# Attention scores of a stacked GNN and FFN kernel: head products on 32 partitions of the array instead of padded keys

**Profile.** The page is one execution under the profiler, slowest core; times in us unless marked ns, Lnnn a source line. Parts: engine busy times, 40 slices in busy tenths (PEclk is TensorE's granted clock), DMA queues, the critical chain, the costliest instruction groups (busy, mean ns, idle before and its releaser), DMA issues.

```text
span 2029.1 us, 40100 instructions
## 1 busy us (share of the span) xinstructions
PE 1698.3 (84%) x12992; PEld 1179.4 (58%) x12992; DVE 1569.5 (77%) x4719; ACT 1082.8 (53%) x3060; POOL 479.4 (24%) x405
## 2 busy tenths in 40 slices
PE   5999999899999992037889988998998899889987
PEld 3666666666666662016656655665566566555653
DVE  6888888888888877845877787778777877787776
ACT  3777666666767772015554555465446544554451
POOL 2111111111111112032233223322322232233220
PEclk9999999999999996567999999999999999999998
DMA  2010001110000104010000000000000100000000
GB/s 63 32 31 31 31 31 36 36 52 31 31 31 31 31 11 138 1 34 22 27 26 20 16 31 26 10 26 31 26 10 26 31 26 10 26 26 31 11 6 16
DMA packets 59288, 58.96 MB, mean 29 GB/s; under 512 B 4960, under 2 KB 58216, under 8 KB 59000
## 3 DMA queue, kind: packets, MB, share of 16 engines
q1 hardware_dynamic: 59064, 58.05, 8.9%
q0 software_dynamic: 192, 0.52, 0.1%
HBM read 41.48 MB, written 17.07 MB: 29 GB/s over the span
## 4 chain that ended last, share of the span: by engine, by line
PE 46%; DVE 30%; issue 12%; ACT 9%; POOL 2%; DVEq 1%; DMA 1%; POOLq 0%; SPq 0%; ACTq 0%
PE big L993 7%; PE work L817 6%; PE big L863 6%; PE big L817 5%; DVE probs L1513 4%; PE turn L878 4%; ACT probs L606 4%; PE big L832 3%; PE work L896 3%; DVE acc L1551 3%; DVE masked L1266 2%; DVE hpre L1640 2%; PE turn L832 2%; DVE z L1222 2%; PE big L1091 2%
## 5 line engine op out<-in xcount | busy, mean ns | idle before, releaser
L1551 DVE SCALAR_TENSOR_TENSOR acc<-big,coef_low,acc 128x256 f32<-128x256 f32 x512 | 246.8, 482 | 96.1 <-PE big L993 85.2
L606 ACT ACTIVATE probs<-masked,negmax 128x256 f32<-128x256 f32 x512 | 253.3, 497 | 65.4 <-DVE negmax L1266 64.7
L483 POOL TENSOR_TENSOR rstd<-var,minus_half 128x2 f32<-128x2 f32 x128 | 91.4, 715 | 750.9 <-DVE var L1218 750.8
L863 PE MATMUL big<-kT,qT 128*128 128x512 f32 x512 | 246.2, 608 | 3.7 <-issue 1.3
L1266 DVE CUSTOM_DVE_ANT_0 masked<-big,mask_nm 128x256 f32<-128x256 f32 x512 | 186.4, 421 | 26.5 <-PE big L863 23.9
L817 PE MATMUL work<-xl,probsT 128*128 128x128 f32 (+1 forms) x1280 | 191.3, 304 | 2.4 <-ACT probsT L761 1.5
L1277 DVE SCALAR_TENSOR_TENSOR probsT_lo<-turn,probsT_hi 128x512 f16<-128x512 f32 x256 | 164.7, 685 | 34.7 <-ACT probsT_hi L647 32.9
L817 PEld LDWEIGHTS work<-xl,probsT 128*128 128x128 f32 x1280 | 174.9, 197 | 17.6 <-ACT probsT L761 4.1
L576 POOL TENSOR_TENSOR wide_masked<-wide,mask_ds 128x1024 f32<-128x1024 f32 x64 | 150.0, 2354 | 142.4 <-DVE negmax L1513 112.8
L606 ACT ACTIVATE probs<-probs,negmax 128x256 f32<-128x256 f32 x320 | 158.9, 498 | 36.5 <-DVE negmax L1513 34.9
L878 PEld LDWEIGHTS turn<-ident,probs 128*128 128x128 f32 x1024 | 113.2, 141 | 109.8 <-DVE probsT_lo L1277 65.0
(11 more groups left out here) (243 smaller groups left out, 3741.9 us busy)
## 6 DMA issues: line engine op xcount, KB each, us to landing
x_in<-in_x_dram SPq DMA_DIRECT2D x32, 256.0 KB, 2.9
adj_in<-in_adj_dram SPq DMA_DIRECT2D x32, 256.0 KB, 3.3
x_dram<-x SPq DMA_DIRECT2D x32, 256.0 KB, 2.2
x_in<-x_dram SPq DMA_DIRECT2D x32, 256.0 KB, 2.8
adj_in<-in_adj_t_dram SPq DMA_DIRECT2D x32, 256.0 KB, 3.2
out_dram<-acc SPq DMA_DIRECT2D x32, 256.0 KB, 2.1
ew_sb<-_ffn_expert_weights_dram SPq DMA_DIRECT2D x1, 2048.0 KB, 7.4
rw_sb<-in_L_ffn_experts_dram SPq DMA_DIRECT2D x2, 1024.0 KB, 11.4
```

Of the source, the lines that this page charges most:

```text
L606: ins = nc.scalar.activation(probs[g][:, j, :], source[:, j, :], ACT.Exp, bias=negmax[g][:, u, j:j + 1], scale=-1.0, accum_out=rowsum[g][: ...
L863: ins = nc.tensor.matmul(big[g][:, b, :], qT[g][:, c, t * P:t * P + P], kT[g][:, c, 2 * b:2 * b + 2, :], start=True, stop=True)
L1551: ins = nc.vector.scalar_tensor_tensor(out=acc[g][:, t, :], in0=bank[m % 2][:, b * D:b * D + D], scalar=coef_low[g][:, t, 2 * two + b:2 * ...
```

**Starting point.**

- Time, median of 3 runs: 2032.62 us (2031.17 to 2042.43)
- Span of the profiled execution: 2029.1 us (this is that execution's own time as the trace shows it)
- TensorE matmuls busy (PE): 1698.3 us, 84%
- VectorE busy (DVE): 1569.5 us, 77%
- ScalarE busy (ACT): 1082.8 us, 53%
- GpSimd busy (POOL): 479.4 us, 24%
- DMA: 29 GB/s over the span

**Computes.**

```python
def heads(t):                       # b=32, n=256, NH=8, DK=32
    return t.reshape(b, n, NH, DK).transpose(0, 2, 1, 3)
q = heads(x @ Wq)
k = heads(x @ Wk)
v = heads(x @ Wv)
scores = jnp.einsum('bhnd,bhmd->bhnm', q, k) / sqrt_dk
scores = jnp.where(adj.astype(bool)[:, None], scores, -jnp.inf)
attn = jax.nn.softmax(scores, axis=-1)
out = jnp.einsum('bhnm,bhmd->bhnd', attn, v)
...
x = x + _L0_gnn_ref(_layernorm(x, axis=-1), adj, L0_gnn_Wq, L0_gnn_Wk, L0_gnn_Wv, L0_gnn_Wo)
x = x + _L0_ffn_ref(_layernorm(x, axis=-1), L0_ffn_gate_w, L0_ffn_experts)
x = x + _L1_gnn_ref(adj, _layernorm(x, axis=-1), ...)
x = x + _L1_ffn_ref(_layernorm(x, axis=-1), ...)
```

**Patch.** The keys are kept once, without padding, by one copy of 128 partitions on ScalarE; VectorE's copies and the clearing of the padded tile are gone. A score product now covers one head: 32 partitions of queries against 32 partitions of keys, 256 columns. A unit has two heads and both node tiles where it had four heads and one node tile; the two heads of a unit alternate, and each has its own bank. The rest of a unit (mask tile, value products, order of the row sums) is indexed to match.

```diff
-        kT = pair("kT", [P, KD, HC, N])
+        kT = pair("kT", [P, KD, N])
...
-                for j in range(2):
-                    ins = nc.scalar.copy(kT[g][DK * j:DK * j + DK, :, j, :],
-                                         big4(g)[DK * j:DK * j + DK, KD:2 * KD, :])
-                ins.then_inc(k_kept_a[g].sem, 1)
+                nc.scalar.copy(kT[g][:, :, :], big4(g)[:, KD:2 * KD, :]).then_inc(k_kept[g].sem, 1)
...
                 def scores(k):
                     g, u = k % 2, k // 2
-                    t, c = u // KD, u % KD
...
-                    for b in range(2):
-                        ins = nc.tensor.matmul(big[g][:, b, :], qT[g][:, c, t * P:t * P + P],
-                                               kT[g][:, c, 2 * b:2 * b + 2, :], start=True, stop=True)
+                    for t in range(NT):
+                        for b in range(2):
+                            c, at = (2 * u + b) // HC, (2 * u + b) % HC * DK
+                            ins = nc.tensor.matmul(big[g][:, b, t * N:t * N + N],
+                                                   qT[g][at:at + DK, c, t * P:t * P + P], kT[g][at:at + DK, c, :],
+                                                   start=True, stop=True)
                     ins.then_inc(scores_made[g].sem, 1)
...
-                        at = (c * HC + j) * DK
+                        t, at = j % 2, (2 * u + j // 2) * DK
...
-                nc.vector.memset(kT[g][:, :, :, :], 0.0).then_inc(setup_step, 1)
...
-            def keep_k(s, g):
-                v.wait_ge(qk_made[g].sem, qk_made[g].now(s))
-                for j in range(2, HC):
-                    ins = nc.vector.tensor_copy(kT[g][DK * j:DK * j + DK, :, j, :],
-                                                big4(g)[DK * j:DK * j + DK, KD:2 * KD, :])
-                ins.then_inc(k_kept_v[g].sem, 1)
...
-                                                                 mask_nm[g][:, u // KD, :], -1.0, -2 * MASKED,
+                                                                 mask_nm[g][:, j % 2, :], -1.0, -2 * MASKED,
...
-                    link(nc.vector.reciprocal(rinv[g][:, :], rowsum[g][:, :]))
+                    link(nc.vector.reciprocal(rinv[g][:, :].rearrange("p (t h) -> p h t", t=NT),
+                                              rowsum[g][:, :].rearrange("p (h t) -> p h t", t=NT)))
...
-                if nxt is not None:
-                    keep_k(nxt, 0)
...
-                    keep_k(nxt, 1)
```

More of the change, by code:

```diff
@@ L289, in bass_gnn_ffn_stack @@
         var_ready, rstd_ready = events2("var_ready", 2), events2("rstd_ready", 2)
-        qk_made, v_made, q_kept, k_kept_a, k_kept_v, v_hi_kept, v_lo_kept = (events2(s) for s in (
-            "qk_made", "v_made", "q_kept", "k_kept_a", "k_kept_v", "v_hi_kept", "v_lo_kept"))
+        qk_made, v_made, q_kept, k_kept, v_hi_kept, v_lo_kept = (events2(s) for s in (
+            "qk_made", "v_made", "q_kept", "k_kept", "v_hi_kept", "v_lo_kept"))
         scores_made, max_ready, exp_done = (events2(s, 4) for s in ("scores_made", "max_ready", "exp_done"))
@@ L854, in scores @@
                     g, u = k % 2, k // 2
-                    t, c = u // KD, u % KD
                     if u == 0:
                         pe.wait_ge(q_kept[g].sem, q_kept[g].now(i))
-                        pe.wait_ge(k_kept_a[g].sem, k_kept_a[g].now(i))
-                        pe.wait_ge(k_kept_v[g].sem, k_kept_v[g].now(i))
+                        pe.wait_ge(k_kept[g].sem, k_kept[g].now(i))
                     else:
                         pe.wait_ge(max_ready[g].sem, max_ready[g].now(i, u))
-                    for b in range(2):
-                        ins = nc.tensor.matmul(big[g][:, b, :], qT[g][:, c, t * P:t * P + P],
-                                               kT[g][:, c, 2 * b:2 * b + 2, :], start=True, stop=True)
+                    for t in range(NT):
[4 more added lines that the diff above has]
+                                                   start=True, stop=True)
                     ins.then_inc(scores_made[g].sem, 1)
@@ L949, in _ @@
             pe.wait_ge(weights_in, 5 * 16)
-            pe.wait_ge(setup_step, 2 + 8)
+            pe.wait_ge(setup_step, 8)
             for g in range(2):
@@ L1195, in _ @@
             v.wait_ge(zeros_ready, 4)
-            v.wait_ge(setup_step, 2)
-            SETUP_STEPS = 2 + 8
+            SETUP_STEPS = 8
             class Links:
@@ L1338, in _ @@
                 nc.vector.tensor_scalar(hi[:, :, :], full[:, :, :], SPLIT, None, ALU.mult).then_inc(setup_step, 1)
-                v.wait_ge(setup_step, 2 + 2 * n + 1)
+                v.wait_ge(setup_step, 2 * n + 1)
                 nc.vector.scalar_tensor_tensor(out=lo[:, :, :], in0=full[:, :, :], scalar=SPLIT, in1=hi[:, :, :],
@@ L1342, in _ @@
             for g in range(2):
-                keep_k(0, g)
                 keep_v_lo(0, g)
```

**Effect.** Slower: a run takes 0.68% more time than it did.

The changed kernel takes 2046.73 us (median of 4 runs, 2046.42 to 2048.6), the kernel before 2032.07 us in the runs beside it. The ratio is 1.0068 with a 95% interval from 1.0052 to 1.0083, so the change makes the kernel slower by 0.7%.

What follows compares the result with a forecast made beforehand. The first loop's chain was taken to run through TensorE in mid-step, with VectorE and ScalarE hardly freer. Gains of 0.8, 0.8 and 0.3 make 1.9 us a step, 30 us over 16 steps: 2002 us, range 1972 to 2038.

Steps and rivals of the forecast that it cites:

- The scores get shorter, near 1.1 us for 1.81: First loop, a unit's scores on TensorE: neighbouring products of two heads run side by side, near 1.1 us for 1.81.
- five slots of 0.22 us: A unit's scores: one head's second record overlaps the next head's first, so eight slots of about 0.22 us become five.
- I take 0.7 us off TensorE per unit: First loop, each unit of 3.27 us on TensorE: shorter scores take 0.7 us off, little of which can be cashed.
- the rivals: No side-by-side products: 2052 us with a partition-changing cost, 2032 without; chances 0.11 for slower, 0.13 for within 0.5%.
- Changing between 32 and 128 partitions costs 0.2 us a unit: TensorE array, six units of each step: changing partitions costs 0.2 us a unit, 1.2 us a step, 19 us.
- the strongest way to a slower kernel: Products don't run side by side and changing partitions costs 0.2 us a unit: 2052 us; chance of slower 0.11.
- 1.9 us per step, 30 us: First loop: gains at first scores, middle and tail give 1.9 us per step, 30 us over 16 steps.
- the 0.8 us forecast for the first scores: Start of a step: the first scores stand alone on the chain at 1.97 us and give some 0.8 us.
- 0.8 for the middle: Middle of a step: VectorE and ScalarE take over at about 3.1 us; perhaps four units give 0.2 each, 0.8 us.
- 0.3 for the tail: Tail of a step, where TensorE is again busy: gives perhaps 0.3 us.
- the dropped key copies gave nothing there: Dropped key copies of 1.40 us end in a 1.93 us wait for TensorE and give nothing.

**Why the prediction was wrong.**

The main cause of the measured outcome is TensorE's clock. The kernel before ran its first loop at full clock. The change let the granted clock fall to half (1.2 of 2.4 GHz) some 3.4 to 5.1 us after the first scores of every step of that loop, for 13.7 or 17.1 us in all but the first and the last; its mean from 50 to 700 us went from 1.00 to 0.85. With sixteen unread products a step, placed where TensorE waits, the clock stayed at 1.00 and the same changed kernel took 2014.22 us instead of 2046.73. So the clock cost 32.5 us. Without that loss the change would have made the kernel faster by 0.9% (ratio 0.9907, 0.9889 to 0.9924; 2014.22 against 2033.31 us of the kernel before beside it), about 19 us. Nearly all of this lies in the first loop: from the start of its first step to that of its last the kernel before took 700.6 us, the changed one 714.3 and the one with the unread products 682.4, and from there to the end they took 1294.4, 1295.4 and 1295.9 us.

**"The scores get shorter, near 1.1 us for 1.81": right.** At full clock a unit's scores took 1.15 us at the start of a step and 1.06 in the middle of it. The reason given also holds, that products of two heads run side by side on different partitions: with both products on the same 32 partitions the scores took 1.92 us. The mechanism behind the number was drawn too narrowly. The forecast let a head start only behind the records issued before it, and counted five slots of 0.22 us. The trace has four, of two records each, and with the order of the products changed so that one head's come first, the scores still took 1.15 us; the two heads overlap whatever their order. The Trainium skill, in TensorEngine Tiling (Array Packing), section Key Properties, says that different tiles can load weights and multiply in parallel; 1.15 against 1.92 us agrees with that.

**"I take 0.7 us off TensorE per unit": the step that failed.** It was worked out at the clock of the kernel before, that clock was taken for given, and a loss of clock stands neither in the sum nor among the rivals. In a step of the changed kernel two units at half clock had 2.01 us of scores, 1.90 of turns and 0.64 of value products, 4.55 us in all, where the kernel before had 1.81, 0.87 and 0.59, together 3.27: TensorE had 1.28 us more per unit there, not 0.7 less. The turns were not touched by the change at all; from start to start they took 0.93 us in a unit of that step at full clock, and 1.76 at half clock. The steps lasted 47.28 and 48.29 us in turn, in the kernel before 46.71, and at full clock with the unread products 45.48. Over the fifteen steps from the first start to the last the loss was 714.3 - 682.4 = 31.9 us, 2.1 us a step; 16 steps give 34 us, close to the 32.5 measured.

**Why the clock fell.** At the start of a step no earlier unit is in flight, and TensorE can only wait for the first maxima and exponentials. Before, the long scores filled most of that wait: in the first 5 us of one step, read from its first scores, TensorE was busy for 4.91 us, and the clock stayed at 1.00. After, it was busy for 3.59 us of that stretch, and in the fourth microsecond the clock fell. With the unread products it was busy for all 5.00, and the clock stayed. Filling this wait removed the fall, so too little work there is the cause. But the unread products also used all 128 partitions, and plain idleness is not all of it. With eight unread products a step the clock from 50 to 700 us was 0.96 where they used 128 partitions and 0.94 where they used 32, at the same busy time; with 32 it fell within 6 us of the start in eight of the 16 steps, with 128 in none. In one of those eight TensorE had idled for only 0.11 us since the step began, 3.1 us earlier. With sixteen unread products, but both score products on the same 32 partitions, it fell after 2.7 us of unbroken work. So what TensorE computed at the start of a step was too little in two ways, in idle time and in partitions used; how the two are weighed was not settled. The Trainium skill, in TensorE: Matmul & The Clock Gate, section What's actually happening, says that the clock is throttled by default and released by activity, according to how busy the engine has recently been; the step that idled agrees with it, the steps that lost the clock while busy show that the busy share of a trace is not the whole measure.

**"Changing between 32 and 128 partitions costs 0.2 us a unit": a cost near it is seen, but it was not what made the kernel slower.** This was named, together with products that do not run side by side, as the strongest way to a slower kernel, at 2052 us. At full clock, from start to start, a unit's turns took 0.93 us for 0.87 before and its value products 0.69 for 0.60, though the change touched neither. They took 0.87 and 0.60 also with the new grouping and padded keys, so the 0.15 us a unit come with the products on 32 partitions beside them; that the changing is the cause was not tested. The scores gave back 0.74 us, and the whole unit went from 3.27 to 2.68 us, 0.59 less. That the time came near 2052 us is chance.

**"1.9 us per step, 30 us": too much even at full clock.** With the clock kept, and the unread products in it, a step was 1.23 us shorter:

```profile
407.91 1.97 PE big L863 x4
...
420.98 1.25 PE turn L878 x8
...
438.17 2.63 PE big L832 x24
```

These rows are of the kernel before; in the kernel with the unread products the same points of a step lie at 398.40, 410.66 and 427.44 us, and the next step starts at 443.88. From the start of a step to the first turn on the chain it went from 420.98 - 407.91 = 13.07 us to 410.66 - 398.40 = 12.26 us, which is the 0.8 us forecast for the first scores. From there to the next queries and keys it went from 438.17 - 420.98 = 17.19 to 427.44 - 410.66 = 16.78 us, 0.41 us where the forecast had 0.8 for the middle and 0.3 for the tail. That part of the sum took VectorE to need 3.1 us of a unit's 3.27; its busy times, 4.88 and 5.00 of 5 us, give 3.2 and 3.27, so VectorE left less than 0.1 us of room a unit and not 0.2. With the unread products VectorE was busy for 4.88 and ScalarE for 5.00 of 5 us there. The rest of the step did not change (16.45 and 16.44 us), so the dropped key copies gave nothing there, as forecast.

**That the regrouping costs nothing was taken silently and is right:** with padded keys and the new grouping the kernel took 2033.17 us, ratio 1.0005.

**What to carry to other kernels.**

Before making products shorter or narrower, look where TensorE's clock is earned: in a loop whose start is a wait for other engines, long products on all partitions may be what keeps it at full speed, and the engine's later, untouched work pays when it falls. A group of instructions that the change didn't touch but that got slower (here the turns, 281 to 343 ns) points to the clock; read it in short stretches, since the mean over the kernel only went from 0.953 to 0.897. Unread products in idle places are a cheap test of such a loss, and here also a cure: the kernel with them is the fastest of the study.

**What the runs showed of the hardware that was not expected.**

- Products of two heads on different groups of 32 partitions overlapped fully in either order of issue: the eight records of a unit started in four pairs and took 1.15 us at full clock, both ways, against 1.92 us on one group of 32.
- Once at half clock, TensorE stayed there for over 10 us although it was busy without a gap: in one step of the changed kernel it was busy for 11.00 of the 11 us from 421 to 432 at 0.50.
- A stretch in which the trace shows TensorE fully busy lost the clock where its products used 32 partitions, one at a time: the clock was 1.00 from 413 to 414 us and 0.50 from 415 to 416 us, with 1.00 us busy in each.
